# An FFN tile on uncentred x, the router gates moved first, and parts of the attention's preparation moved into the attention

### What is the reference?

```python
xn = _layernorm(x)                                  # x: 4 x 2048 x 4096, f32
# attention: 32 heads, queries from 12 latents, keys and values from 4 latents
C_q = xn @ Wq_d + bq_d;  C_kv = xn @ Wkv_d + bkv_d
q = (C_q @ W_qk + b_qk).reshape(b, s, 32, 4)
attn = softmax(einsum('bqhd,bkd->bhqk', q, C_kv) / sqrt(4))
V = (C_kv @ Wv_u + bv_u).reshape(b, s, 32, 128)
s = einsum('bhqk,bkhd->bqhd', attn, V).reshape(b, s, 4096) @ Wo + bo
# FFN: base matrix plus LoRA of the 2 best of 28 experts, rank 8
base = xn @ base_W.T;  top_vals, top_idx = top_k(xn @ gate_W.T, 2)
gate_full = scatter(softmax(top_vals))              # tokens x 28
h = einsum('nd,erd->ner', xn, lora_A) * (gate_full * 2)[:, :, None]
g = silu(base + einsum('ner,eor->no', h, lora_B))
return x + s * g
```

### What was edited?

Units 2 and 3 (the second tile) are computed on raw x right after the first stage, while the statistics become ready, with their own correction by the mean; the two banks that held LoRA and gate projections are copied out by ScalarE first. The second loop then holds units 4 and 5, and from its 18th turn on units 6 and 7. The gate chain begins after 4 centred tiles and its first copy is on VectorE. Of 8 query pairs one is made in the loop, 7 in the attention (on VectorE's eviction); variance, deviation and latents of the other half move into the first attention steps. The attention holds units 8 to 51, none in steps 0 to 2, and the matmuls of a unit are spread over its steps by weights for the other work in a step. The tanh of a final product comes one step earlier on ScalarE. Transfers are put in another order: tiles 1 and 2 whole ahead of the other half of x, tile 3 before its 15th piece.

```diff
-    UA, UT = 7, 52
+    UA, UT = 8, 52
...
-    ffn_at = [[] for _ in range(STEPS)]
-    for first, n, s0 in ((UA, 22, 0), (UA + 22, UT - UA - 22, STEPS // 2)):
-        for i in range(n):
-            a, b = s0 + 128 * i // n, s0 + 128 * (i + 1) // n
-            lo = 0
-            for u in range(a, b):
-                hi = -(-NKI * (u + 1 - a) // (b - a))
-                ffn_at[u].append((first + i, lo, hi))
-                lo = hi
-    unit_end = {blk[-1][0]: u for u, blk in enumerate(ffn_at)}
+    spans = []
+    for first, n, s0, s1 in ((UA, 21, 3, STEPS // 2), (UA + 21, UT - UA - 21, STEPS // 2, STEPS)):
+        spans += [(first + i, s0 + (s1 - s0) * i // n, s0 + (s1 - s0) * (i + 1) // n) for i in range(n)]
+    unit_end = {unit: b - 1 for unit, a, b in spans}
+    ends = sorted(unit_end.values())
 
 
     extra_at = [[] for _ in range(STEPS)]
-    ends = sorted(unit_end.values())
-    extra_at[6].append(("k", 0, 0))
+    extra_at[0].append(("b", 1, 0))
+    extra_at[8].append(("k", 0, 0))
+    for n in range(1, 8):
+        extra_at[8 * n - 3].append(("q", n, 0))
     m_step = ends[2:2 + KT]
     for m in range(KT):
         extra_at[m_step[m]].append(("m", m, 0))
     for ph in range(3):
         extra_at[64 * (ph + 1) + 3].append(("d", ph, 0))
+    f_step = []
     for n in range(13):
-        at = max(133 + 7 * n, unit_end.get(4 * n + 2, 0) + 3)
-
-        extra_at[min(u for u in ends if u >= at and u not in (193, 194, 195))].append(("f", n, 0))
+        at = max(136 + 7 * n, unit_end.get(4 * n + 2, 0) + 4)
+
+        f_step.append(min(u for u in ends if u >= at and not 193 <= u <= 197 and u not in f_step))
+        extra_at[f_step[n]].append(("f", n, 0))
+
+    cost = {"b": 9, "q": 3, "k": 2, "m": 3, "d": 5, "f": 4}
+    ffn_at = [[] for _ in range(STEPS)]
+    for unit, a, b in spans:
+        more = [sum(cost[e[0]] for e in extra_at[u]) for u in range(a, b)]
+        mean = (NKI + sum(more)) / (b - a)
+        lo, due = 0, 0.0
+        for u in range(a, b):
+            due += max(0.0, mean - more[u - a])
+            hi = NKI if u == b - 1 else max(lo, min(NKI - 1, round(due)))
+            if hi > lo:
+                ffn_at[u].append((unit, lo, hi))
+            lo = hi
...
         small_at = [[] for _ in range(KT)]
-        small_at[5].append(("t", 0))
-        for n, i in enumerate((8, 9, 10, 11, 12, 14, 16, 18, 20, 21, 22, 23, 24, 25, 26, 27)):
-            small_at[i].append(("q", n))
-        for n, i in enumerate((13, 15, 17, 19)):
-            small_at[i].append(("g", n))
-        small_at[29].append(("k", 0))
+        for i, e in ((1, ("t", 0)), (8, ("g", 0)), (9, ("g", 1)), (10, ("g", 2)), (11, ("g", 3)), (20, ("q", 0)),
+                     (22, ("q", 1)), (24, ("k", 0))):
+            small_at[i].append(e)
...
+            for mo in (1, 2):
+                for i in range(4):
+                    bw_piece(g, mo, i)
+            g.dma_start(out=wqkz[:, :], in_=dwqk.ap()).then_inc(d_cst, 16)
+            g.dma_start(out=id_b[:, :], in_=did.ap()).then_inc(d_cst, 16)
+            g.dma_start(out=sel8[:, :], in_=dsel8.ap()).then_inc(d_cst, 16)
             for o in range(KT):
-                if o in (0, 6, 14, 22):
-                    i = (o + 2) // 8
-                    bw_piece(g, 1, i)
-                    bw_piece(g, 2, i)
-                if o == 6:
-                    g.dma_start(out=wqkz[:, :], in_=dwqk.ap()).then_inc(d_cst, 16)
-                    g.dma_start(out=id_b[:, :], in_=did.ap()).then_inc(d_cst, 16)
-                    g.dma_start(out=sel8[:, :], in_=dsel8.ap()).then_inc(d_cst, 16)
-                if o == 28:
-                    for i in range(3):
-                        g.wait_ge(p_li, i + 1)
+                if o == 14:
+                    g.wait_ge(p_ffn, 4)
+                    for i in range(4):
                         bw_piece(g, 3, i)
                 xo_load(g, o)
-            g.wait_ge(p_ffn, 4)
-            bw_piece(g, 3, 3)
             g.wait_ge(p_ffn, 6)
             bw_load(g, 4)
...
+            if kind == "b":
+
+                if n == 0:
+                    t.wait_ge(a_st, 2)
+                pair_free(t, e)
+                row_spread(t, (24, 32)[n], 2 * (pair[e] % 3))
+            elif kind == "q":
+
+                pair_free(t, e)
+                for c in range(2):
+                    mm = t.matmul(pair_bank(e, c), wqkz[:, n * 128:(n + 1) * 128], ckv4[0:32, tok(c)], start=True, stop=True,
+                                  skip_group_check=True)
+                mm.then_inc(p_q, 1)
...
-                t.wait_ge(a_q, 16)
+                t.wait_ge(a_q, 2)
+            elif u % 16 == 0 and u < 128:
+                t.wait_ge(v_q, u // 8)
...
             t.wait_ge(a_st, 1)
             t.wait_ge(v_ncl, 1)
             row_spread(t, 24, 5)
-            t.wait_ge(a_mean, 1)
-            row_spread(t, 32, 5)
-
-            t.wait_ge(v_h, 2)
+            t.wait_ge(a_h, 1)
+            for kt in range(KT):
+                if kt % 8 == 0:
+                    t.wait_ge(d_bp[1][kt // 8], 16)
+                if kt == 8:
+                    t.wait_ge(a_mean, 1)
+                    row_spread(t, 32, 5)
+                ffn_mm(t, 2, kt, 0)
+                ffn_mm(t, 3, kt, 1).then_inc(p_raw, 1)
+            t.wait_ge(a_h, 2)
+            for kt in range(KT):
+                mm = t.matmul(bank(2)[:, 0:8], bw_tile(1)[:, kt * 128:(kt + 1) * 128], ones8[:, :], start=(kt == 0),
+                              stop=(kt == KT - 1), skip_group_check=True)
+            mm.then_inc(p_rs, 1)
+
+            t.wait_ge(v_ncl, 2)
+            done = 0
             for i in range(KT):
                 t.wait_ge(v_cen, i + 1)
                 if i % 8 == 0:
-                    t.wait_ge(d_bp[1][i // 8], 16)
                     t.wait_ge(d_bp[2][i // 8], 16)
-                for un in range(2, 6):
-                    mm = ffn_mm(t, un, i, un - 2)
-                if i % 8 == 7:
-                    mm.then_inc(p_li, 1)
+                for c in range(2):
+                    ffn_mm(t, 4 + c, i, 2 + c)
                 for e in small_at[i]:
                     small_mms(t, e)
-                if i == 22:
+                if i == 13:
                     t.wait_ge(v_hg, 4)
-                    for un, k in ((0, 7), (1, 4)):
+                    for un, k in ((0, 7), (1, 4), (2, 0), (3, 1)):
                         ffn_mm(t, un, KT, k)
                         ffn_mm(t, un, KT + 1, k).then_inc(p_ffn, 1)
+                if i >= 17:
+                    upto = -(-KT * (i - 16) // 15)
+                    for kt in range(done, upto):
+                        if kt == 0:
+                            t.wait_ge(v_f, 2)
+                        if kt % 8 == 0:
+                            t.wait_ge(d_bp[3][kt // 8], 16)
+                        for c in range(2):
+                            ffn_mm(t, 6 + c, kt, (7, 4)[c])
+                    done = upto
                 if i >= 2:
                     oth_stats(t, i - 2)
-            for un in range(2, 6):
-                ffn_mm(t, un, KT, un - 2)
-                ffn_mm(t, un, KT + 1, un - 2).then_inc(p_ffn, 1)
+            for un, k in ((4, 2), (5, 3), (6, 7), (7, 4)):
+                ffn_mm(t, un, KT, k)
+                ffn_mm(t, un, KT + 1, k).then_inc(p_ffn, 1)
             oth_stats(t, KT - 2)
             oth_stats(t, KT - 1)
-
-            ffn_block(t, 6, 0, 17)
-            t.wait_ge(a_st, 2)
-            t.wait_ge(v_f, 2)
-            t.wait_ge(v_ka, 1)
-            row_spread(t, 24, 4)
-            ffn_block(t, 6, 17, NKI)
-            t.wait_ge(a_mean, 2)
-            row_spread(t, 32, 4)
+            extra_mms(t, ("b", 0, 0))
...
-            half_stats(0, 5, mean_f)
+            s.activation(h2_f[0:NLA - N1, :], bank(0, 2)[0:NLA - N1], AF.Identity).then_inc(a_h, 1)
+            half_mean(0, 5, mean_f)
+            half_msq(0, mean_f)
+            s.activation(h1_f[:, :], bank(2, 2), AF.Identity).then_inc(a_h, 1)
             half_rstd(0, rstd)
...
             s.activation(st_f[:, :], bank(6), AF.Identity).then_inc(a_st, 1)
-            s.wait_ge(v_f, 2)
-            half_stats(1, 4, h1_f)
-            half_rstd(1, var_f)
-            latents(1)
+            s.wait_ge(v_f, 4)
+            half_mean(1, 0, h1_f)
...
             for u in range(STEPS):
-                for e in extra_at[u]:
-                    if e[0] == "f":
-                        if fin_no[e] == 0:
-                            s.wait_ge(v_a, 2)
-                        elif u >= 193:
-                            s.wait_ge(v_a, 3)
-                        tanh(e)
+                if u == 1:
+                    half_msq(1, h1_f)
+                elif u == 2:
+                    half_rstd(1, var_f)
+                elif u == 5:
+                    latents(1)
+                if u + 1 in f_step:
+                    n = f_step.index(u + 1)
+                    if n == 0:
+                        s.wait_ge(v_a, 2)
```

(166 more changed lines are left out.)

14 lines of the change are left out of this document (6 added, 8 removed).

### What did one profiled run look like?

One profiled execution on the slowest core, in us unless ns is written; L12 is line 12 of the kernel. 1 busy time (PEld: TensorE's weight loads), 2 busy tenths in 40 slices (PEclk: granted clock), 3 DMA queues, 4 the chain that ended last, 5 costly groups with the idle time before them and its releaser, 6 DMA issues.

```text
span 925.3 us, 15137 instructions; the slowest of 8 cores (911.7 to 925.3 us)
## 1 busy us (share of the span) xinstructions
PE 809.1 (87%) x5389; PEld 306.0 (33%) x5488; DVE 257.6 (28%) x314; ACT 619.1 (67%) x646; POOL 79.2 (9%) x153
## 2 busy tenths in 40 slices
PE   2887779669999998999997989889699999799986
PEld 1433223223333333333332333333233333244332
DVE  1000867110000012000012331331412020478854
ACT  2443657268989987989887778878678888412100
POOL 4241122000000000000000000000000000000000
PEclk9999779789999999999999999999899999999989
DMA  8999689525677664677786688886324232669971
GB/s 123 165 162 162 91 126 156 104 46 95 127 129 125 133 127 83 129 130 139 140 159 127 136 193 173 168 183 160 70 71 95 49 73 49 168 157 247 268 221 69
DMA packets 39463, 123.23 MB, mean 133 GB/s; under 512 B 4032, under 2 KB 4416, under 8 KB 31712
## 3 DMA queue, kind: packets, MB, share of 16 engines
q0 software_dynamic: 21264, 88.55, 56.4%
q1 hardware_dynamic: 18128, 33.71, 11.1%
HBM read 194.01 MB, written 16.78 MB: 228 GB/s over the span
## 4 chain that ended last, share of the span: by engine, by line
PE 71%; DMA 13%; DVE 6%; issue 5%; ACT 3%; POOL 0%; DVEq 0%; ACTq 0%; SPq 0%; POOLq 0%
PE arena L338 46%; PE arena L430 9%; PE arena L447 9%; DMA xb<-xT_own 5%; DMA xr<-xT_own 3%; DMA bw<-bwl 2%; PE arena L416 2%; DVE tbuf L742 1%; PE arena L399 1%; ACT pbuf L704 1%; DMA xst<-xT_oth 1%; DMA outT<-xr 1%; PE arena L457 1%; ACT xsq L649 1%; DMA bwr<-bwl 1%
## 5 line engine op out<-in xcount | busy, mean ns | idle before, releaser
L704 ACT ACTIVATE pbuf<-arena 128x1024 bf16<-128x1024 f32 x512 | 490.9, 1021 | 88.9 <-PE arena L430 77.3
L338 PE MATMUL arena<-xb,bwr 128*128 128x512 bf16 x1899 | 482.9, 392 | 37.4 <-DVE xb L713 10.4
L338 PEld LDWEIGHTS arena<-xb,bwr 128*128 128x128 bf16 x1984 | 175.6, 100 | 275.1 <-issue 117.0
L430 PE MATMUL arena<-q,ckv 6*128 6x512 bf16 x1024 | 103.7, 386 | 8.5 <-ACT pbuf L704 7.3
L447 PE MATMUL arena<-pbuf,kaug 128*32 128x512 bf16 x1024 | 102.5, 390 | 0.0
L718 DVE TENSOR_TENSOR f1b<-arena,rstd 128x512 f16<-128x512 f32 x24 | 16.6, 691 | 220.2 <-PE arena L338 220.2
L718 DVE TENSOR_TENSOR f0b<-arena,rstd 128x512 f16<-128x512 f32 x24 | 16.6, 691 | 180.7 <-PE arena L338 180.7
L430 PEld LDWEIGHTS arena<-q,ckv 6*128 6x128 bf16 x1024 | 26.8, 91 | 118.5 <-issue 118.5
L623 ACT ACTIVATE xsq<-xb 128x1024 bf16<-128x1024 bf16 x32 | 33.6, 1056 | 36.9 <-DMA xb<-xT_own 29.1
L416 PE MATMUL arena<-abuf,mbuf 128*128 128x512 bf16 x124 | 32.9, 395 | 22.8 <-ACT pbuf L704 18.0
L269 POOL DMA_DIRECT2D bwr<-bwl x28 | 14.8, 529 | 439.6 <-PE arena L338 439.6
(11 more groups left out here) (119 smaller groups left out, 409.0 us busy)
## 6 DMA issues: line engine op xcount, KB each, us to landing
wor<-wol POOLq DMA_DIRECT2D x32, 1024.0 KB, 11.9
bwr<-bwl POOLq DMA_DIRECT2D x28, 1088.0 KB, 10.3
xr<-xT_own SPq DMA_DIRECT2D x32, 512.0 KB, 7.6
outT<-xr SPq DMA_DIRECT2D x32, 512.0 KB, 7.1
xb<-xT_own POOLq DMA_DIRECT2D x32, 256.0 KB, 17.6
xst<-xT_oth POOLq DMA_DIRECT2D x32, 256.0 KB, 10.7
bwr<-bwl POOLq DMA_DIRECT2D x9, 256.0 KB, 13.0
la_b<-la POOLq DMA_DIRECT2D x4, 504.0 KB, 20.2
```

Of the source, the lines that this page charges most:

```text
L338: return t.matmul(bank(k), w, x, start=(ki == 0), stop=(ki == NKI - 1), skip_group_check=True)
L430: mm = t.matmul(pair_bank(("s", u, j // 2), j % 2), ckv4[32 * j:32 * j + 6, kt * 128:(kt + 1) * 128], qslot(c, hf, i2)[32 * j:32 * j + 6, ...
L704: s.activation(pslot(u, half), bank(p, 2), AF.Exp).then_inc(a_exp, 1)
```

### What were the times without the change?

| | before |
|---|---|
| time, median of 3 runs | 926.23 us (lowest 925.64) |
| profiled execution, its own time | 926.84 us |
| its span on the slowest core | 925.3 us (cores 911.7 to 925.3) |
| TensorE busy | 809.1 us, 87% |
| ScalarE busy | 619.1 us, 67% |
| VectorE busy | 257.6 us, 28% |
| chain that ended last, by engine | PE 71%, DMA 13%, DVE 6%, issue 5%, ACT 3% |
| HBM read, written | 194.01 MB, 16.78 MB |

### What was expected?

The prediction took TensorE to bound the attention after unit 7 leaves it. Its terms, 23 + 7.7 - 3 - 3 + 3, gave a gain of about 27 us, hence 899 us, range 884 to 914 us.

### What happened to the run time?

Slower: a run takes 3.3% more time than it did.

The changed kernel takes 957.92 us (median of 4 runs, 957.0 to 958.1) against 926.23 us for the kernel before on the same chip: a ratio of 1.033, 95% interval 1.031 to 1.036. It is slower by some 31 us. The profiled execution took 957.0 us, its span on the slowest core is 955.5 us. The kernels' times in this document are medians of undisturbed executions; a few others, most with one die at a lower granted clock, took some per cent longer and are left out.

What follows compares the result with a forecast made beforehand.

Steps and rivals of the forecast that it cites:

- the spread of the FFN matmuls: Attention steps: levelled blocks, together with the earlier tanh, may gain 3 us.
- TensorE bounds the attention: Attention: once unit 7, 34 matmuls or 7.7 us, has left it, TensorE sets its time.
- The wait that I read as the gain: Attention: final products wait 18.0 us for exponentials; levelled blocks and the earlier tanh may take 3 us of it.
- was to end near the same time: Second loop: same transfers; some 9 us to win from DMA, about as much lost to tile 3's wait and drained ring.
- 9 us of idle DMA: Second loop: DMA at 0.71 from 100 to 130 us leaves some 9 us to win.
- Units 2 and 3 on raw x: After the first stage: their 64 matmuls, 14.5 us, fit the stall there.
- My strongest counter-case: Gate chain and blocked ring hold the loop up by 25 us, first attention steps slow; kernel ends at about 925 us.
- The gap ahead of the attention: Between last statistics and first exponential: 27.8 us before, 5 us expected after, so about 23 us gained.
- The first steps: Start of the attention: some 3 us lost for steps without FFN work and ScalarE's statistics among the exponentials.
- The seven late query pieces: Attention: 14 query matmuls there cost 3 us.
- The unit that left the attention: Attention: unit 7, 34 matmuls, leaves it, a gain of 7.7 us.

### Why was the prediction wrong?

I forecast 899 us, with a range of 884 to 914; 957.9 were measured, against 926.2 before. The main cause is the spread of the FFN matmuls over the attention's steps by weights. It alone made the kernel 34.7 us slower, and I had put it down, together with the earlier tanh, as a gain of 3 us.

- **The spread of the FFN matmuls, taken as -3 us with the tanh, was about +35 us.** The changed kernel with all weights at 0, an even spread, took 923.2 us, 34.7 less. The kernel before with the new weights and nothing else took 958.7 us against 928.0 without them (ratio 1.034). The step of the argument that failed was that TensorE bounds the attention: true of its average and of most steps, but not of the steps with other work (a product of Wo, a final product, a query piece), and from these the weights took matmuls. The time in which such a step's FFN matmuls lie is set by ScalarE: its two exponentials take 1.82 us with 3 of these matmuls or with 6. The matmuls that had filled it for nothing went to steps that TensorE paces, at 0.216 us each; for the 151 that were moved that would be 32.6 us. In steps 128 to 200 TensorE's clock carries a part that I had at nothing: five of nine steps left with one FFN matmul had a granted clock of 0.68 to 0.72 and took 8.3 us more together than with the even spread.
- **The wait that I read as the gain had another end.** Final products waited 18.0 us for exponentials, and I took that as time that fewer FFN matmuls in those steps would free in part. The weights did not touch it: put on the kernel before they left it at 18.3 us. In the changed kernel it is 3.1 us with the weights and 3.0 without, so other parts of the change took it away.
- **The second loop, with the other half's statistics, was to end near the same time: it ended 20.6 us later** (statistics evicted at 192.2 us, 171.7 before). I had seen that the transfer of tile 3 waits for LoRA matmuls with the ring drained behind it, and set it off against 9 us of idle DMA. It held the queue for 18.2 us and TensorE for 12.8, and the gates' products, one per turn, made TensorE and VectorE wait for each other in turns of 3.5 us. With the wait put behind four more pieces of x and the products one tile later, the loop's end came at 176.0 us and the kernel took 938.5 us, 19.5 less. Units 2 and 3 on raw x did not fit the stall whole, as I had it: the first piece of the other half came to TensorE at 111.4 us instead of 100.1. My strongest counter-case had the loop held up by 25 us, and I gave it too little weight.
- **The gap ahead of the attention, taken as 23 us, was right**: 3.8 us from the statistics to the first exponential instead of 27.8.
- **The first steps, taken as 3 us, cost 16.6** on the slowest core (52.0 us for 16 steps, 35.4 before), and still 11.8 with the loop and the spread put right. ScalarE's four latent copies alone stand 4.65 us between exponentials there, tile 4 lands 11 us after its issue at the end of the loop, and the clock was at its lower level for 20.5 us of these steps, 5.3 before. On the five cores with 10.2 us of it these steps took 44.4 to 46.5 us, on the three with 13.7 to 20.5 us of it 50.1 to 52.7, so the clock goes with some of the cost. Which of these carries how much was only read from the trace, not tried; issuing tile 5 earlier changed nothing visible.
- **The seven late query pieces, taken as 3 us**, cost 5.7 us in steps 16 to 64 with the weights (seen with the pieces left out). With the even spread the steps that hold them were longer by an estimated 2.9 us, so the term was about right and the rest was the weights.
- **What I left out on the good side**: with weights 0 steps 64 to 128 took 6.9 us less than before and steps 128 to 200 12.4 less. The unit that left the attention, which I had counted at 7.7 us, the later final products, the earlier tanh and a copy that frees PSUM ahead of a reciprocal of 3.36 us lie there, and so does the fall of the final products' wait by 15 us; they were not separated.

So the parts of the change that move work into idle stretches were worth something: with the even spread, the loop put right and tile 5 issued earlier the kernel takes 906.0 us against 925.5 before, 2.1% less (interval 1.8 to 2.4%). That this is near the forecast of 899 is luck in part: its first steps cost 11.8 us where I had 3, and steps 64 to 200 gained 17.5 us where I had 7.7 for a unit.

### What carries over to other kernels?

In a loop that two engines pace in turn, look at what ends each step last before moving work between steps. Work in a step that the other engine paces is free, and taking it out to make the steps look equal costs its full time elsewhere. Before a wait is counted as a gain, find what ends it: here the matmuls that were moved had no part in it. And a transfer queue that stands behind a wait holds every transfer after it, so a wait belongs behind all pieces that a ring can still take.

### What did the runs show of the hardware?

The granted clock can fall in thin steps inside an otherwise full stretch. In the changed kernel nine steps between 128 and 200 were left with one FFN matmul; in one of them TensorE had waited 1.06 us and then 0.29 us before four matmuls took 1.86 us instead of 1.02. In five of the nine the clock fell (mean 0.68 to 0.72 over the step), in four it stayed at 1.00. In all, the clock was at 1.2 GHz for 20.5 us of steps 128 to 200, against 3.4 us with the same matmuls spread evenly. In the kernel before with the weights it was 37.4 us, against 13.7 without. I had counted no cost of the clock in the attention.
